# Attention stage of a four-stage kernel: plain 64-row scores, three score slots, side work spread over the key tiles, unrolled

## The chip, the cores and the metric

One core of a Trainium2 chip runs the whole program. The metric is the device time in microseconds (us) of one execution. Its engines are TensorE (PE for matmuls, PEld for its weight loads), VectorE (DVE), ScalarE (ACT), GpSimd (POOL) and SyncE (SP, which issues most of the DMAs).

## What is computed

Four residual layers over x of shape 4 x 1024 x 256, float32: a delta-rule linear attention, a mixture of 8 experts, a softmax attention, and a second mixture of experts. The change is in the third, cut here to what matters:

```python
# x: 4 x 1024 x 256, already layer-normalised; 16 heads of 64
q = jnp.einsum('bsd,hpd->bhsp', x, q_w) + q_b
k = jnp.einsum('bsd,hpd->bhsp', x, k_w) + k_b
v = jnp.einsum('bsd,hpd->bhsp', x, v_w) + v_b
scores = jnp.einsum('bhqp,bhkp->bhqk', q, k) / jnp.sqrt(jnp.float32(P))
attn = jax.nn.softmax(scores, axis=2)
ctx = jnp.einsum('bhqk,bhkp->bqhp', attn, v)
out = ctx.reshape(B, S, H * P) @ l_w.T + l_b
```

The softmax runs over axis 2, the queries, not the keys. So each key has its own maximum and its own sum, and the sum's reciprocal can be put on that key's row of v.

## The kernel before

Stages follow one another with a barrier between them: the delta layer, experts, `attention_layer` (line 1049), experts. The attention stage goes over 4 batches x 8 pairs of heads x 8 key tiles of 128 keys. For a key tile and a head the scores lie in PSUM as 128 keys x 1024 queries. VectorE takes each row's maximum and makes -max/8 of it (`maximum`, lines 1321 and 1323); ScalarE writes the exponential to `E` and sums it (`exponentials`, line 1232); VectorE turns the two heads' sums into reciprocals and scales the 128 x 64 tile of v (`scale_values`, lines 1330 and 1335). TensorE multiplies the scaled values with `E` and accumulates the context of both heads over the 8 key tiles in `mix`, the two heads in the two column halves of the array (`context`, line 1442). After the last key tile ScalarE copies `mix` to `CT` (line 1253).

Scores are made in split precision. Q and K are each kept as a rounded part and a remainder: ScalarE writes the rounded part out of PSUM (lines 1219 and 1225), VectorE the remainder (1297, 1305) and a copy of it into the other half of the partitions (1310). A score tile is then 4 matmuls of 128 rows for one head: parts KH and KL times two halves of the queries (`scores`, line 1431).

The next pair's projections are cut into six pieces: q in two halves of 512 tokens, k in two (line 1419), v in two (line 1414). `piece_of` puts them at key tiles 0, 1, 3, 4, 6 and 7, between the scores of the first and of the second head; tiles 2 and 5 have none. Pieces go through two PSUM banks. The scores have two slots of two banks, one for each head, and each waits for the exponential that last read its slot. TensorE's order within a tile is: scores of the next tile, head 0; piece; scores of the next tile, head 1; context of this tile. When the last pair of a batch is done, TensorE turns the next batch's normalised x (line 1390, copied by ScalarE at 1205), and then makes all 8 output tiles of the batch in one go, 128 matmul records (`output`, line 1454), to which VectorE adds the residual (1342). Each engine's program is a loop over batches with a loop over pairs inside (`over_pairs`, line 1120), with semaphore values counted in registers. SyncE fetches the q and k weights of a pair by slices of 128 KB (line 1149), x for the normalisation and for the residual, and stores the result (line 1178).

The tile's order on TensorE is these lines of `body`:

```python
scores(*after, 0, its)
for kind, q in piece_of(t, turn, end):
    project(kind, ...)
scores(*after, 1, its)
context(n, t)
```

Of the kernel before, what the change touches and what calls it, by code (L numbers as in the profile page):

```python
# [1048 lines left out]
def attention_layer(nc, consts, x, WqT, WkT, WvT, bq, bk, bv, WoT, bo, out):  # L1049
# [4 lines left out]

    QH = S // 512
    UNITS = 2 * TB
    held = []
    with ExitStack() as ctx:
# [3 lines left out]
        def sem(n):  # L1069
# [3 lines left out]
        score = [ctx.enter_context(nc.psum_tensor(f"at_score{i}", [P, S], F32)) for i in range(2)]  # L1073
        mix = ctx.enter_context(nc.psum_tensor("at_mix", [P, S], F32))
# [3 lines left out]
        wqk = sb("wqk", [P, 2, 2, KD, P])  # L1078
        wv = sb("wv", [P, KD, H * DH])
        wo = sb("wo", [P, HP, D])  # L1080
        b_q, b_k = sb("b_q", [P, HP]), sb("b_k", [P, HP])
# [10 lines left out]
        xT = sb("xT", [P, KD, S])  # L1092
        Q = sb("Q", [P, 2, 2, S], F32R)
        KH = sb("KH", [P, 2, 2, S], F32R)
        KL = sb("KL", [P, 2, 2, S], F32R)
        V = sb("V", [P, 2, TB, P])
        E = sb("E", [P, 4, S])
        top, ntop, esum, rsum = (sb(n, [P, 4]) for n in ("top", "ntop", "esum", "rsum"))
        Vs = sb("Vs", [P, 4, DH])
        CT = sb("CT", [P, HP, S])  # L1100

        const_in, eps_ok, x_in, r_in, res_ok, stored = map(sem, ("const_in", "eps_ok", "x_in", "r_in", "res_ok", "stored"))
        stats, moments, std_ok, rstd_ok, xn_ok, xT_ps, xT_ok = map(
            sem, ("stats", "moments", "std_ok", "rstd_ok", "xn_ok", "xT_ps", "xT_ok"))
        q_ps, qh_ok, ql_ok, k_ps, kh_ok, kl_ok, v_ps, v_ok = map(
            sem, ("q_ps", "qh_ok", "ql_ok", "k_ps", "kh_ok", "kl_ok", "v_ps", "v_ok"))
        s_ps, top_ok, ntop_ok, e_ok, rsum_ok, vs_ok, c_ps, ct_ok = map(
            sem, ("s_ps", "top_ok", "ntop_ok", "e_ok", "rsum_ok", "vs_ok", "c_ps", "ct_ok"))
        o_ps, y_ok = sem("o_ps"), sem("y_ok")
        late_in = sem("late_in")  # L1110
        w_in = [sem(f"w_in{u}") for u in range(2)]
        start_counts(nc, held)

        ALL_CONST = 16 * 3 + START
        ALL_LATE = 16 * 4 + START
# [4 lines left out]
        def over_pairs(eng, body):  # L1120

            def batch(b, last):
                with eng.Fori(0, HP // 2 - 1) as a2:
                    for u in range(2):
                        body(b, a2 * 2 + u, u, b * (HP // 2) + a2, False, False)
                body(b, HP - 2, 0, b * (HP // 2) + HP // 2 - 1, False, False)
                body(b, HP - 1, 1, b * (HP // 2) + HP // 2 - 1, not last, last)

            with eng.Fori(0, B - 1) as b:
                batch(b, False)
            batch(B - 1, True)

        def piece_of(t, turn, end):

            if end:
                return []
            if turn:
                return {3: [("q", 0), ("q", 1)], 5: [("k", 0), ("k", 1)], 7: [("v", 0), ("v", 1)]}.get(t, [])  # L1140
            return {0: [("q", 0)], 1: [("q", 1)], 3: [("k", 0)], 4: [("k", 1)], 6: [("v", 0)], 7: [("v", 1)]}.get(t, [])
# [4 lines left out]
        def _(sp):  # L1146
            def weights_of(a, parity):
                for i, wt in enumerate((WqT, WkT)):
                    sp.dma_start(wqk[:, parity, i], wt.rearrange("(k p) n -> p k n", p=P)[:, :, bass.ts(a, P)]
                                 ).then_inc(w_in[parity], 16)  # L1150

# [12 lines left out]
            def next_weights(n, a, parity):  # L1164
                sp.wait_ge(k_ps, n * 2 + 2 + START)
                weights_of(a, parity)

            def batch(b, last):
                with sp.Fori(0, HP // 2 - 1) as a2:
                    for u in range(2):  # L1170
# [12 lines left out]
            with sp.Fori(0, B - 1) as b:  # L1183
                batch(b, False)
# [350 lines left out]
```

## Time and profile before

| | |
|---|---|
| median of 3 runs | 3417.58 us (3416.83 to 3418.59) |
| the profiled execution | 3416.43 us |
| its span | 3414.6 us |
| granted TensorE clock, mean share of full speed | 0.942 |
| attention stage, first load to the next stage's first load | 1531.17 to 3171.53 us |

Times in the views are from the span's start. Busy time of PE counts a matmul record from its start to its modelled end, so records overlap in it. Every float32 matmul of the program leaves two records, one in the split-precision scores. In the timeline an entry such as "x8" merges eight records, and its duration is that of their union.

### The profile page before, as it was taken

What the parts mean: (1) busy time and instruction counts of PE and PEld (TensorE: products, weight loads), DVE (VectorE), ACT (ScalarE), POOL (GpSimd) and SP (SyncE); (2) the same over time, 40 slices, a digit from 0 to 9 for tenths busy, and PEclk for the clock granted to TensorE, in tenths of its full rate; (3) what the DMA queues carried; (4) which work ended last, traced back from release to release, by engine and by line L of the source; (5) the groups of instructions that cost most, each with busy time, mean ns of one, the idle gap of its engine ahead of it and who ended that gap; (6) DMA issues with size and microseconds to landing.
All of it is one profiled execution on the core that took longest, in us unless ns stands there. A gap on an engine that the chain in (4) does not pass through costs nothing. (4 is left out here: it accounts for less than half of the span.)

```text
span 3414.6 us, 77116 instructions
## 1 busy us (share of the span) xinstructions
PE 2929.7 (86%) x31640; PEld 1939.9 (57%) x31640; DVE 1975.7 (58%) x4452; ACT 1332.4 (39%) x2067; POOL 422.8 (12%) x268
## 2 busy tenths in 40 slices
PE   6899899989986569977999899998999989999538
PEld 4676676766765457764444544445444454445536
DVE  4665565655654422216777567784777757775311
ACT  2233233332321100005666456663666636664102
POOL 1222222122221421110000000000000000000041
PEclk9999999999998589998999999999999999999569
DMA  5323323233232422201000010000000000000513
GB/s 162 56 43 56 52 46 58 46 53 57 42 54 66 169 86 80 81 28 55 7 6 19 1 35 3 6 19 29 7 6 6 16 31 7 3 3 0 189 53 118
DMA packets 388804, 158.50 MB, mean 46 GB/s; under 512 B 286010, under 2 KB 377125, under 8 KB 388497
## 3 DMA queue, kind: packets, MB, share of 16 engines
q1 hardware_dynamic: 361746, 109.41, 14.3%
q10 hardware_dynamic: 20992, 33.56, 2.8%
q0 software_dynamic: 5760, 11.12, 1.0%
q8 instruction: 233, 3.82, 0.5%
q14 instruction: 73, 0.60, 0.1%
HBM read 94.33 MB, written 63.67 MB: 46 GB/s over the span
## 5 line engine op out<-in xcount | busy, mean ns | idle before, releaser
L1232 ACT ACTIVATE at_E<-at_score,at_ntop 128x1024 f32<-128x1024 f32 x512 | 571.1, 1116 | 653.5 <-DVE at_ntop L1323 643.2
L1321 DVE TENSOR_REDUCE at_top<-at_score 128x1 f32<-128x1024 f32 x512 | 625.8, 1222 | 139.6 <-PE at_score L1431 135.9
L1442 PE MATMUL at_mix<-at_E,at_Vs 128*64 128x512 f32 x2048 | 498.5, 608 | 35.8 <-DVE at_Vs L1335 35.6
L1431 PE MATMUL at_score<-at_Q,at_KH 128*128 128x512 f32 x1024 | 404.1, 476 | 81.6 <-ACT at_E L1232 56.8
L1431 PEld LDWEIGHTS at_score<-at_Q,at_KH 128*128 128x128 f32 x1024 | 164.2, 190 | 362.9 <-ACT at_E L1232 175.9
L1431 PE MATMUL at_score<-at_Q,at_KL 128*128 128x512 f32 x1024 | 322.5, 396 | 0.0
L1442 PEld LDWEIGHTS at_mix<-at_E,at_Vs 128*64 128x64 f32 x2048 | 124.5, 136 | 279.3 <-issue 217.3
L1419 PE MATMUL at_bank<-at_xT,at_wqk 128*128 128x512 f32 x512 | 239.8, 593 | 5.0 <-ACT at_xT L1205 2.6
L458 DVE TENSOR_TENSOR dl_part<-dl_TB,dl_blk 128x1 f32<-128x1 f32 (+14 forms) x480 | 150.4, 313 | 130.2 <-DMA dl_blk<-dl_g_blocks 120.1
L1431 PEld LDWEIGHTS at_score<-at_Q,at_KL 128*128 128x128 f32 x1024 | 193.6, 189 | 45.7
L1040 PE MATMUL m_bank<-m_w,m_hid 128*128 128x256 f32 (+1 forms) x896 | 198.4, 380 | 0.7 <-DVE m_hid L950 0.7
L355 ACT ACTIVATE dl_sq<-dl_low 128x1024 f32<-128x1024 f32 x32 | 32.8, 1024 | 424.8 <-PE dl_low L544 424.8
L1022 PE MATMUL m_bank<-m_rowsT,m_w 128*128 128x320 f32 (+1 forms) x768 | 179.8, 395 | 0.9 <-DVE m_rowsT L935 0.9
L1040 PEld LDWEIGHTS m_bank<-m_w,m_hid 128*128 128x128 f32 (+1 forms) x896 | 158.1, 178 | 38.0 <-issue 7.1
L1225 ACT ACTIVATE at_KH<-at_bank,at_b_k 64x512 fp32r<-64x512 f32 x256 | 174.2, 680 | 7.1 <-PE at_bank L1419 2.1
L1192 POOL TENSOR_TENSOR at_x_res<-at_x_res,at_b_o 128x2048 f32<-128x2048 f32 x4 | 18.2, 4547 | 1257.2 <-DMA at_x_res<-x 1226.5
L1022 PEld LDWEIGHTS m_bank<-m_rowsT,m_w 128*128 128x128 f32 x768 | 136.2, 195 | 42.8 <-DVE m_rowsT L935 1.6
L314 POOL TENSOR_TENSOR dl_T<-dl_TS,dl_cst 128x1024 f32<-128x1024 f32 x32 | 60.6, 1894 | 764.5 <-DMA dl_TS<-dl_t_blocks 764.5
L304 POOL TENSOR_TENSOR dl_B<-dl_G,dl_cst 128x1024 f32<-128x1024 f32 x64 | 149.3, 2354 | 39.4 <-DVE dl_G L442 39.4
L840 ACT ACTIVATE m_hid<-m_bank 128x320 f32<-128x320 f32 x64 | 28.0, 437 | 311.7 <-PE m_bank L1022 311.7
L544 PE MATMUL dl_low<-dl_wk,dl_xc 128*128 128x512 f32 x256 | 142.1, 706 | 2.6 <-DVE dl_PT L447 2.6
L1419 PEld LDWEIGHTS at_bank<-at_xT,at_wqk 128*128 128x128 f32 x512 | 96.0, 189 | 83.6 <-issue 73.6
(160 smaller groups left out, 4397.8 us busy)
## 6 DMA issues: line engine op xcount, KB each, us to landing
dl_g_blocks<-dl_G SPq DMA_DIRECT2D x64, 256.0 KB, 4.1
m_w<-L_ffn_W ACTq DMA_DIRECT2D x16, 1024.0 KB, 7.6
m_w<-L_ffn_w ACTq DMA_DIRECT2D x16, 1024.0 KB, 7.8
dl_t_blocks<-dl_TB SPq DMA_DIRECT2D x32, 256.0 KB, 2.7
m_x_all<-x SPq DMA_DIRECT2D x16, 512.0 KB, 8.4
slots<-dl_empty SPq DMA_DIRECT2D x25, 260.0 KB, 8.9
m_rows<-slots SPq DMA_DIRECT2D x8, 650.0 KB, 4.1
dl_x_ln<-L_attn_x SPq DMA_DIRECT2D x64, 64.0 KB, 3.8
```

Of the source, the lines that this page charges most:

```text
L304: pool.tensor_tensor(heads(dst[:, b % 2]), heads(G[:]), by_head(cst[:, C_LVL + l * C:C_LVL + (l + 1) * C]), ALU.mult).then_inc(done, 1)
L314: pool.tensor_tensor(heads(T16[:]).rearrange("p n (q c) -> p n q c", c=SUB), *on_diagonal(TS[:]), ALU.mult).then_inc(t16_ok, 1)
L458: dve.tensor_tensor(part[:, 0:t, 0:t], TB2[:, 0, 0:t, 0:t].rearrange("p s c -> p c s"), blk[:, 0:t, t].unsqueeze(1).broadcast_to([P, t, t] ...
L544: last = pe.matmul(c_ps[:, i], xc[:, b % NXC, k], wk[:, k, i * 512:(i + 1) * 512], start=(k == 0), stop=(k == KD - 1))
L1022: product = pe.matmul(bank[2 + n % 4][:, 0:half], w1[:, u, k, f * P:(f + 1) * P], rowsT[:, k, q * half:(q + 1) * half], start=(k == 0), st ...
L1040: product = pe.matmul(bank[6 + j % 2][0:rp, 0:D], hid[:, f, j * rp:(j + 1) * rp], w2[:, u, f], start=(f == 0 and not biased), stop=(f == F ...
L1225: act.activation(KH[HEAD[to], parity, h, cols], bank[q][HEAD[h]], ACT.Identity, bias=b_k[HEAD[h], bass.ds(a, 1)]).then_inc(kh_ok, 1)
L1232: act.activation(E[:, i % 4], score[h][:], ACT.Exp, scale=1.0 / 8.0, bias=ntop[:, i % 4:i % 4 + 1], accum_out=esum[:, i % 4:i % 4 + 1]).th ...
L1321: dve.tensor_reduce(top[:, i % 4:i % 4 + 1], score[h][:], AX.X, ALU.max).then_inc(top_ok, 1)
L1419: last = pe.matmul(bank[q][:], wqk[:, parity, 0 if kind == "q" else 1, k], xT[:, k, q * 512:(q + 1) * 512], start=(k == 0), stop=(k == KD ...
L1431: last = pe.matmul(score[h][:, q * 512:(q + 1) * 512], part[:, parity, h, t * P:(t + 1) * P], Q[:, parity, h, q * 512:(q + 1) * 512], star ...
L1442: last = pe.matmul(mix[HEAD[h], q * 512:(q + 1) * 512], Vs[:, i], E[:, i, q * 512:(q + 1) * 512], start=(t == 0), stop=(t == TB - 1))
```

## The change

All of it is in `attention_layer`. Q and K are kept once, in plain float32, with the two heads of a pair in the two halves of the partitions; the 1/8 and the bias are applied to q when it is copied out of PSUM, so the exponential has no scale, and the reduction gives the negated maximum at once. The scores are 4 float32 matmuls per key tile for both heads, each with 64 rows of K as weights and 512 columns of Q. PSUM holds a ring of three score slots of two banks and `mix`. Unit 2g + h (tile g, head h) uses slot (2g + h) mod 3; the slot left over, `spare(g)`, takes tile g's side work: a quarter of q or of k (256 tokens) and one key tile of v for the next pair, in every tile. In pair 5 of a batch each tile also turns one tile of the next batch's x, and in pair 0 of the next batch each tile makes one output tile of the batch before; the last batch's outputs are summed over 7 pairs within the last pair, and over the eighth after it. All q and k weights are loaded once, xT and CT are doubled, and all engines' programs are unrolled. `since(eng, s, n)` is a wait that is left out where n is not positive. The diff, cut to its core:

```diff
-        score = [ctx.enter_context(nc.psum_tensor(f"at_score{i}", [P, S], F32)) for i in range(2)]
-        bank = [ctx.enter_context(nc.psum_tensor(f"at_bank{i}", [P, 512], F32)) for i in range(2)]
+        ring = [ctx.enter_context(nc.psum_tensor(f"at_ring{i}", [P, 2, 512], F32)) for i in range(3)]
+        mix = ctx.enter_context(nc.psum_tensor("at_mix", [P, 2, 512], F32))
...
+        def spare(g):
+            return ring[(2 * g + 1) % 3]
...
+            for g in range(NG):
+                if g + 1 < NG:
+                    exponentials(g + 1, 0)
...
+                if n + 1 < NP:
+                    keep_chunk(n + 1, t, spare(g)[:, 0, 0:CH])
+                if turned:
+                    keep_turned(*turned, spare(g)[:, 0, CH:CH + KD * P])
+                if g + 1 < NG:
+                    exponentials(g + 1, 1)
...
+            def maximum(g, h):
+                i = (2 * g + h) % 4
+                dve.wait_ge(s_ps, 2 * g + h + 1)
+                since(dve, e_ok, 2 * (g - 2) + h + 1)
+                dve.tensor_reduce(ntop[:, i:i + 1], ring[(2 * g + h) % 3][:].rearrange("p i s -> p (i s)"), AX.X,
+                                  ALU.max, negate=True).then_inc(ntop_ok, 1)
...
+            for g in range(NG):
+                if g + 1 < NG:
+                    maximum(g + 1, 0)
+                    maximum(g + 1, 1)
+                turned, output = side(g)
+                if output:
+                    dve.wait_ge(o_ps, output_tiles(g))
+                if n + 1 < NP:
+                    keep_values(n + 1, t, spare(g)[:, 1, 0:P])
+                if output:
+                    add_residual(output[0], output[1], output_tiles(g), spare(g)[:, 1, P:P + D])
...
+                if g + 1 < NG:
+                    scale_values(g + 1)
...
+            def scores(g):
...
+                        pe.wait_ge(qk_ok, TB * done + (g - 2) % TB + 1)
+                        pe.wait_ge(v_ok, TB * done + (g - 2) % TB + 1)
...
+                since(pe, e_ok, 2 * (g - 1) + 1)
+                for q in range(2):
+                    for h in range(2):
+                        last = pe.matmul(ring[(2 * g + h) % 3][:, q], K[HEAD[h], n % 2, t * P:(t + 1) * P],
+                                         Q[HEAD[h], n % 2, q * 512:(q + 1) * 512], start=True, stop=True)
+                        if q == 1:
+                            last.then_inc(s_ps, 1)
...
+            def side_work(g):
...
+                pe.wait_ge(e_ok, 2 * g + 2)
+                if n + 1 < NP:
+                    pe.wait_ge(xT_ok, TB * ((n + 1) // HP + 1))
+                    chunk(n + 1, t, spare(g)[:, 0, 0:CH]).then_inc(qk_ps, 1)
+                    if turned:
+                        turn(*turned, spare(g)[:, 0, CH:CH + KD * P])
+                    values(n + 1, t, spare(g)[:, 1, 0:P]).then_inc(v_ps, 1)
+                if made:
+                    b, j, pairs = made
+                    pe.wait_ge(ct_ok, b * HP + len(pairs))
+                    output(b, j, pairs, spare(g)[:, 1, P:P + D]).then_inc(o_ps, 1)
...
+            for g in range(NG):
+                if g + 1 < NG:
+                    scores(g + 1)
+                side_work(g)
+                context(g)
+            pe.wait_ge(ct_ok, NP)
+            for j in range(TB):
+                output(B - 1, j, range(HP - 1, HP), bank[j][:, 0:D]).then_inc(o_ps, 1)
```

## Rows read from the trace of the kernel before

**Rows 1.** The page's first part: busy time and share of the span by engine.
```profile
PE 2929.7 (86%) x31640; PEld 1939.9 (57%) x31640; DVE 1975.7 (58%) x4452; ACT 1332.4 (39%) x2067; POOL 422.8 (12%) x268
```

**Rows 2.** The table of windows: stretch, its length, busy time of each engine, clock, DMA.
```profile
1575.90:1620.80 44.90, 42.16 (x177) 21.73 (x176) 35.06 (x70) 27.94 (x46) 0.00 (x0) 1.00 0.02 7
1941.80:2030.60 88.80, 80.91 (x346) 51.00 (x340) 47.74 (x94) 34.47 (x55) 4.55 (x1) 1.00 0.10 31
```

**Rows 3.** The timeline of TensorE in mid-stage: start, duration, engine, line, operation, tiles, count.
```profile
1944.97 27.89 PE L1454 MATMUL at_bank<-at_wo,at_CT 128*128 128x256 f32 x128 [1.86 <-ACT at_CT L1253]
...
1998.06 0.73 PE L1431 MATMUL at_score<-at_Q,at_KH 128*128 128x512 f32 x2
...
1999.09 1.88 PE L1419 MATMUL at_bank<-at_xT,at_wqk 128*128 128x512 f32 x4
...
2001.83 1.94 PE L1442 MATMUL at_mix<-at_E,at_Vs 128*64 128x512 f32 x8
...
2002.74 0.14 PEld L1442 LDWEIGHTS at_mix<-at_E,at_Vs 128*64 128x64 f32 x2 [0.29 <-issue]
...
2003.70 0.73 PE L1431 MATMUL at_score<-at_Q,at_KH 128*128 128x512 f32 x2
...
2010.47 1.95 PE L1414 MATMUL at_bank<-at_wv,at_xT 128*128 x16
...
2012.17 0.70 PE L1431 MATMUL at_score<-at_Q,at_KH 128*128 128x512 f32 x2
```

**Rows 4.** Groups of instructions by line and form: count, busy us, mean ns, idle before.
```profile
L1442 PE MATMUL at_mix<-at_E,at_Vs 128*64 128x512 f32 x2048 | 498.5, 608 | 35.8 <-DVE at_Vs L1335 35.6
L1431 PE MATMUL at_score<-at_Q,at_KH 128*128 128x512 f32 x1024 | 404.1, 476 | 81.6 <-ACT at_E L1232 56.8 <-DVE at_KL L1310 22.5 <-issue 0.6
...
L521 PE MATMUL dl_low<-dl_KQ 64*64 64x128 f32 x2048 | 71.1, 281 | 11.3 <-ACT dl_OT L392 8.6 <-issue 2.1 <-ACT dl_KQ L371 0.3
```

**Rows 5.** The timeline in the last pair, which has no projections.
```profile
3108.69 1.22 DVE L1321 TENSOR_REDUCE at_top<-at_score 128x1 f32<-128x1024 f32 x1
...
3109.94 0.15 DVE L1323 TENSOR_SCALAR at_ntop<-at_top 128x1 f32<-128x1 f32 x1
...
3111.45 1.12 ACT L1232 ACTIVATE at_E<-at_score,at_ntop 128x1024 f32<-128x1024 f32 x1
...
3112.69 0.17 DVE L1330 RECIPROCAL at_rsum<-at_esum 128x2 f32<-128x2 f32 x1 [1.27 <-ACT at_E L1232]
...
3113.22 1.22 DVE L1321 TENSOR_REDUCE at_top<-at_score 128x1 f32<-128x1024 f32 x1
```

**Rows 6.** The timeline at the stage's end.
```profile
3131.47 3.14 PE L1442 MATMUL at_mix<-at_E,at_Vs 128*64 128x512 f32 x8 [2.13 <-DVE at_Vs L1335]
...
3135.79 29.41 PE L1454 MATMUL at_bank<-at_wo,at_CT 128*128 128x256 f32 x128 [1.18 <-ACT at_CT L1253]
...
3165.69 0.39 SPq L1178 DMA_DIRECT2D x<-at_x_res  x1
...
3171.53 0.35 SPq L744 DMA_DIRECT2D m_cst<-consts  x1
```

**Rows 7.** The timeline at the stage's beginning.
```profile
1531.17 0.37 SPq L1152 DMA_DIRECT2D at_x_ln<-x  x1
...
1549.41 3.67 PE L1419 MATMUL at_bank<-at_xT,at_wqk 128*128 128x512 f32 x8 [0.88 <-ACT at_xT L1205]
...
1552.27 4.51 POOL L1192 TENSOR_TENSOR at_x_res<-at_x_res,at_b_o 128x2048 f32<-128x2048 f32 x1 [30.68 <-DMA at_wo<-L_attn_l_w]
...
1575.89 1.94 PE L1442 MATMUL at_mix<-at_E,at_Vs 128*64 128x512 f32 x8
```

**Rows 8.** Groups by line and form: copies and adds out of PSUM.
```profile
L1342 DVE TENSOR_TENSOR at_x_res<-at_bank,at_x_res 128x256 f32<-128x256 f32 x32 | 13.6, 424 | 108.8 <-PE at_bank L1454 108.8
...
L1205 ACT ACTIVATE at_xT<-at_bank 128x512 f32<-128x512 f32 x16 | 8.9, 597 | 3.0 <-PE at_bank L1390 3.0
L1253 ACT ACTIVATE at_CT<-at_mix 128x1024 f32<-128x1024 f32 x8 | 8.1, 1018 | 3.9 <-PE at_mix L1442 3.9
```

More of the change, by code:

```diff
@@ L1118, in attention_layer, with since, side, turned_tiles @@
         HEAD = [slice(0, DH), slice(DH, P)]
[L1120 to L1141, printed above, removed]
+        def since(eng, s, n):
+            if n > 0:
+                eng.wait_ge(s, n)
+        def spare(g):
+            return ring[(2 * g + 1) % 3]
+        def side(g):
+            n, t = g // TB, g % TB
+            b, a = n // HP, n % HP
+            turned = (b + 1, t) if a == TURN and b + 1 < B else None
+            output = None
+            if a == 0 and b > 0:
+                output = (b - 1, t, range(HP))
+            if n == NP - 1:
+                output = (b, t, range(HP - 1))
+            return turned, output
+        def turned_tiles(g):
+            return TB + sum(side(i)[0] is not None for i in range(g + 1))
+        def output_tiles(g):
+            return sum(side(i)[1] is not None for i in range(g + 1))
         block = ctx.enter_context(nc.Block())
@@ L1435, in context, with turn, chunk @@
-            def context(n, t):
-                pe.wait_ge(vs_ok, n * UNITS + 2 * t + 2 + START)
+            def turn(b, j, ps):
+                pe.wait_ge(xn_ok, TB * b + j + 1)
+                for k in range(KD):
+                    last = pe.transpose(ps[:, k * P:(k + 1) * P], xn[:, j, k * P:(k + 1) * P], ident[:])
+                last.then_inc(xT_ps, 1)
+            def chunk(n, i, ps):
+                b, a, cols = n // HP, n % HP, slice((i % 4) * CH, (i % 4 + 1) * CH)
+                w = wq if i < 4 else wk
+                for k in range(KD):
+                    last = pe.matmul(ps, w[:, k, a * P:(a + 1) * P], xT[:, b % 2, k, cols],
+                                     start=(k == 0), stop=(k == KD - 1))
+                return last
@@ new lines, in values, with output @@
+            def values(n, t, ps):
+                b, a = n // HP, n % HP
+                for k in range(KD):
+                    last = pe.matmul(ps, xT[:, b % 2, k, t * P:(t + 1) * P], wv[:, k, a * P:(a + 1) * P],
+                                     start=(k == 0), stop=(k == KD - 1))
+                return last
+            def output(b, j, pairs, ps):
+                for a in pairs:
+                    last = pe.matmul(ps, CT[:, b % 2, a, j * P:(j + 1) * P], wo[:, a],
+                                     start=(a == pairs[0]), stop=(a == pairs[-1]))
+                return last
@@ L1458, in body @@
-            def body(b, a, parity, twos, turn, end):
-                n = b * HP + a
-                for t in range(TB):
-                    after = (n, t + 1) if t + 1 < TB else (n + 1, 0)
-                    its = parity if t + 1 < TB else 1 - parity
-                    last = end and t == TB - 1
-                    if not last:
-                        scores(*after, 0, its)
-                    for kind, q in piece_of(t, turn, end):
-                        project(kind, b + 1 if turn else b, b, n + 1, 0 if turn else a + 1, 1 - parity, twos + parity, q)
-                    if not last:
-                        scores(*after, 1, its)
-                    context(n, t)
-                    if turn and t in (1, 2):
-                        turn_x(b + 1, 2 * t - 2)
-                        turn_x(b + 1, 2 * t - 1)
-                if turn or end:
-                    output(b, end)
```

446 lines of the change are left out of this document (167 added, 279 removed).

## Prediction

> **What bounds the kernel now.** I read the page first: TensorE is busy 86% of the span and nothing else comes near [rows 1], so the question is which part of TensorE's time in the attention stage goes away. The stage runs from 1531.2 (its first load) to 3171.5 us (the next stage's first load) [rows 6, 7], 1640.3 us. The chain of waits ends in the last expert stage, which the change leaves alone, so a stage's saving goes one for one into the span. The table of windows then gives a head pair's period: 44.9 us, TensorE 42.16 busy, VectorE 35.06, ScalarE 27.94; a turn of batch takes 88.8 us [rows 2]. Four batches of 8 head pairs with 8 key tiles each make 256 tiles, 5.61 us apiece in a regular pair.
>
> The timeline of TensorE shows what one tile costs when nothing is waited for [rows 3]. Tile at 1998.06: the first head's four score matmuls take 1.03 (to 1999.09); projection and second head's scores take 2.74 (to 2001.83); the context takes 1.87 (to the next scores at 2003.70). The context's weight loads run 0.14 and pause 0.29 (2002.74), so a step is 0.43; each holds two of its eight matmul records, four steps are 1.72, and 0.15 is the switch between kinds of matmul and the first load. A projection piece is four such steps alone, 1.72, which leaves 1.02 for the second head. Value pieces: 2010.47 to 2012.17, 1.70 for 16 matmuls. Demand per tile: 1.03 + 1.02 + 1.87 = 3.92, and six pieces a pair, 6 x 1.71 = 10.3: 41.6 us a pair. The other 3.3 us of 44.9 are stalls: the context waits for VectorE's scaled values, scores for ScalarE's exponential (the idle columns of [rows 4]). My reading is that two score slots and lumpy side work cause both.
>
> **The change, part by part.** (1) Scores. Before, eight split-precision matmuls of 128 rows per tile, 2.05 us. After, four plain float32 ones of 64 rows, two records each, the two heads in different row halves of the array and different banks. No row shows a 64 x 128 tile. Lower bound: full overlap of the halves, as the context's column halves have it: four steps of 0.43 = 1.72. Upper bound: none, 8 x 0.43 = 3.44. The nearest row is the delta stage's 64*64 matmul with 128 columns, four tiles in turn, two of them row halves: 2048 in 71.1 us, 35 ns each, while an unpacked one of 128 columns takes 1.70/16 = 106 ns [rows 3, 4]. That is threefold packing, impossible if row halves took turns. I take 1.72.
>
> (2) Switches. Tile shapes now go score, side work, context: three switches per tile instead of two. The price is the 0.15 above, so scores with their switch are 1.87; the context stays 1.87.
>
> By the Trainium skill ("TensorEngine Tiling (Array Packing)", Key Properties) changing the tiling mode, not just the tile, drains TensorE; rival B is that rule as a mechanism of this kernel. The Trainium skill ("TensorE: Matmul & The Clock Gate", Single matmul latency) puts the part of one warm matmul beyond its columns at 398/2.4 = 166 ns; an estimate from these, if each of three switches cost that on top of the 0.15, is 0.5 us a tile and 123 us in all. The trace speaks against so much, since its 0.15 is a whole switch.
>
> (3) Side work: one quarter-projection (four records of 256 columns) and one value tile (four of 128) in every tile. Output matmuls of 256 columns cost 27.89/128 = 0.218 [rows 3]; so 4 x 0.218 + 4 x 0.106 = 1.30, against the old average of 10.3/8 = 1.29: the same work, spread evenly. With a switch of 0.15: 1.45.
>
> Sum of a regular tile: 1.87 + 1.45 + 1.87 = 5.19, taken as **5.2 us**. That is the old demand, 5.2, so all gain in the tiles is from stalls, and I have to show that they go. Count from the end of a score group: both heads' scores are there at 0.1. VectorE: maxima 1.22 each [rows 5], the negation being part of the reduction (the 0.15 us instruction at 3109.94 goes), done at 1.35 and 2.6. ScalarE: first exponential from 1.4, result with its sum 1.2 later (3111.45 to the reciprocal at 3112.69), at 2.6. ScalarE then copies the projection quarter: 128x512 takes 597 ns and 128x1024 1018 [rows 8], so 256 columns about 0.39, to 2.9; second exponential to 4.1; reciprocal and scaling 0.53 (3112.69 to 3113.22 [rows 5]), to 4.7. VectorE's value tile (below the 0.42 of a 128x256 add [rows 8], about 0.3) fits before the exponential ends. Next scores need the first exponential (2.6), the copied quarter (2.9) and values (3.0), while TensorE reaches them at 1.45 + 1.87 = 3.3. The next context needs 4.7 and comes at 6.7. The loop VectorE-ScalarE-VectorE closes at about 4.7; in the last pair, where no side work runs, the same loop is seen at 4.53 (3108.69 to 3113.22 [rows 5]). So TensorE sets 5.2 with 0.3 to 0.5 of slack at the tightest place.
>
> (4) The steps between first context starts: before, 1575.89 to 3131.47, 1555.6 us [rows 6, 7]. After: 247 tiles x 5.2 = 1284.4. Outputs of a batch ride in the next batch's first pair, 16 x 0.218 = 3.49 in each of 24 tiles, 83.7; TensorE pays for them wherever they are. Turning x adds two transposes to 24 tiles: at least two records of 128 columns, 0.21, at most those and two more switches, 0.51; I take 0.4, 9.6 in all. The last pair has no projections but 14 output matmuls a tile: 1.87 + 3.05 + 0.15 + 1.87 = 6.94, seven times 48.6, and 5.1 for the last, which makes no scores. Sum 1431.4: **124.2 saved**. Statistics and normalisation, one 256-column operation a tile, at about the 0.42 of such an add, and one small one, fall into VectorE's wait for the second exponential; without that cover they would cost some 0.6 x 48 = 29. ScalarE's two table loads per turn stay, three times.
>
> (5) The end: before, 3131.47 to 3171.53, 40.1 us: context, a copy of 1.02, 128 output matmuls in 29.41, the store 5.84 [rows 6, 8]. Only 16 outputs are left there: 1.94 + 1.2 + 3.5 + 0.45 + 5.84 = 12.9. **27.2 saved.**
>
> (6) The beginning: before, 44.7 us to the first context, 18.2 of it up to the first projection (1531.17 to 1549.41) and 26.5 of projections with their copies in two banks in turn [rows 7]. Now eight quarters go into eight banks: 32 records x 0.218 = 7.0, values 32 x 0.106 = 3.4, scores 1.9; then maximum and exponential 2.5, second scores and side work 3.3: 18.1, and 1 to 2 more for statistics and single turns ahead of them, 38 in all: **6.7 saved**. Full q and k weights come in place of slices, 1.5 MB more. All loads, 5.2 MB, had landed when GpSimd began at 1552.27 [rows 7], 0.25 MB/us, so the late ones arrive by 1554, needed at 1558. Between 0 (if they are late) and 9 saved.
>
> (7) SyncE drops two 128 KB loads a pair and their wait; nothing was queued on them that TensorE needed. GpSimd gets one tiny multiply, hidden under the loads. The unrolled program drops counter arithmetic on the sequencers; the unrolled delta stage keeps 35 ns a matmul [rows 4], so fetching costs nothing seen.
>
> Total: 124.2 + 27.2 + 6.7 = 158.1. The profiled execution took 3416.43 (span 3414.6 and 1.8 around it), 1.15 below the median of 3417.58, which is within the runs' own spread. 3416.4 - 158.1 = 3258 us.
>
> **Rivals.** A. A wait takes the old stalls' place: the slack of 0.3 at the score hand-over (ScalarE's quarter copy stands between the exponentials) is used up, and the 0.36 a tile stay: + 247 x 0.36 = 89, 3347. For it: every hop of the loop adds 0.04 to 0.1; against: the loop of 4.53 in the last pair. B. Going into the row-halved form waits out a matmul's whole tail: its record is 608 ns at steps of 430 [rows 4], 0.18 more a tile: 247 x 0.18 = 44, 3302. Against it the 0.15 of the switches seen. C, the other side: row halves of 128 columns take turns. The score group is 3.44, 1.72 more x 256 = 440: **3698**, slower. It decides from 0.62 us per group (158/256), a group of more than 2.5. Against it rows 4. D. The change does not do what it says: halves overlap in part and slack goes, the stage ends where it was, within 20 us of 3416. E. The new switches hide behind the queue of loaded weights and cost nothing, 5.2 - 0.3 = 4.9 a tile: - 74, 3184.
>
> **How the numbers follow.** Forecast (3215 to 3290) 0.60, B 0.11, A 0.13, E 0.04, C 0.07, D 0.05 (0.01 faster, 0.02 same, 0.02 slower). A measurement of this kernel tells about 0.2%, 7 us, from no change. Faster 0.89, same 0.02, slower 0.09. The likeliest case gives 3258; the range takes in A, B and the bounds of the beginning on either side of the forecast, and leaves out C, D and E, 0.16, and some of the forecast's own tail: 3213 to 3350.
>
> **What would show it.** Right: tiles 5.1 to 5.35 us apart; score records in pairs that start together, a group of 1.7 to 1.9; TensorE idle under 2% in a regular pair; the negation gone from VectorE; pairs of about 69 us at each batch's start and none of 88; 16 outputs at the end. Wrong: a score group above 2.5, or TensorE waiting in every tile for ScalarE's quarter or VectorE's scaled values (A), or gaps of 0.3 at each change of kind (B).

## The result, and the profile after

The changed kernel takes **3272.37 us** (median of 4 runs, 3268.74 to 3275.95) against 3418.09 of the kernel before (4 runs of the same comparison): a ratio of 0.958, 95% interval 0.9565 to 0.9595, 4.2% faster. The forecast was 3258, in a range of 3213 to 3350. The profiled execution took 3275.95 with a span of 3274.2, so span against span 140.4 us are saved, where 158.1 were forecast.

The page's first part of the kernel after, to be laid beside [rows 1]:

```profile
PE 2920.0 (89%) x32152; PEld 1862.0 (57%) x32152; DVE 1661.4 (51%) x3756; ACT 1152.2 (35%) x1955; POOL 422.3 (13%) x269
```

TensorE is as busy as before in microseconds (2929.7, now 2920.0), while the span is 140 shorter. VectorE gave up 314 us and ScalarE 180. Neither engine was near full, but what stands in VectorE's queue still decides how long TensorE waits; the point on stalls below shows it. Windows of the kernel after: a regular pair, the eight tiles with outputs of a batch's first pair, the whole stage from its first load to the next stage's first load; and for the last of these the same stretch of the kernel before.

```profile
1609.13:1651.45 42.32, 42.32 (x193) 19.64 (x192) 25.08 (x49) 22.22 (x42) 0.00 (x0) 1.00 0.00 1
...
1901.85:1971.82 69.97, 69.97 (x322) 42.70 (x321) 28.33 (x56) 24.74 (x46) 0.00 (x0) 1.00 0.00 1
...
1529.66:3031.12 1501.46, 1476.03 (x6720) 728.33 (x6720) 851.22 (x1677) 733.79 (x1356) 18.32 (x5) 0.99 0.04 12
```

```profile
1531.17:3171.53 1640.36, 1486.13 (x6208) 807.19 (x6208) 1163.90 (x2373) 914.41 (x1468) 18.19 (x4) 0.98 0.05 15
```

The stage went from 1640.36 to 1501.46 us, 138.9 of the 140.4; the other 1.5 lie ahead of it, in work that the change leaves alone. In it TensorE's busy time fell by only 10.1 us. The other 129 are time in which it waited: 154.2 of the 1640 before, 25.4 of the 1501 now. A regular pair is 42.32 us long with TensorE busy for all 42.32; before it was 44.90 with 42.16 [rows 2].

The timeline of two tiles in mid-stage, all engines, that answers to [rows 3, 5]:

```profile
1700.02 0.47 ACT L1189 ACTIVATE at_Q<-at_ring,at_b_q 128x256 f32<-128x256 f32 x1
...
1700.93 1.99 PE L1368 MATMUL at_ring<-at_Q,at_K 64*128 64x512 f32 x8
...
1702.85 1.13 PE L1331 MATMUL at_ring<-at_xT,at_wq 128*128 128x256 f32 x4
1702.95 2.35 DVE L1261 TENSOR_REDUCE at_ntop<-at_ring 128x1 f32<-128x1024 f32 x2 [0.72 <-PE at_ring L1368]
...
1703.82 0.61 PE L1338 MATMUL at_ring<-at_wv,at_xT 128*128 128x128 f32 x4
1704.21 1.12 ACT L1198 ACTIVATE at_E<-at_ring,at_ntop 128x1024 f32<-128x1024 f32 x1 [2.63 <-DVE at_ntop L1261]
...
1704.35 1.94 PE L1398 MATMUL at_mix<-at_E,at_Vs 128*64 128x512 f32 x8
...
1705.31 0.46 ACT L1189 ACTIVATE at_Q<-at_ring,at_b_q 128x256 f32<-128x256 f32 x1
...
1705.67 1.11 ACT L1198 ACTIVATE at_E<-at_ring,at_ntop 128x1024 f32<-128x1024 f32 x1
...
1706.22 1.13 PE L1368 MATMUL at_ring<-at_Q,at_K 64*128 64x512 f32 x4
```

Read TensorE's starts: scores 1700.93, side work 1702.85, context 1704.35, the next scores 1706.22. The steps are 1.92, 1.50 and 1.87, and the tile is 5.29 us with no bracket of idle time on a TensorE line. The bracket of 2.63 on ScalarE's first exponential and that of 0.72 on VectorE's maxima say who waits now. The quarter of q for the tile ends at 1700.49 (1700.02 + 0.47) and the scores start at 1700.93: this is the tightest hand-over. The maxima begin 0.10 after TensorE has turned from the scores to the side work, the first exponential 1.26 later, the quarter copy 1.10 after that.

The groups of the stage by line and form (count, busy, mean ns, idle before them), to be laid beside [rows 4, 8]:

```profile
L1368 PE MATMUL at_ring<-at_Q,at_K 64*128 64x512 f32 x2048 | 510.3, 617 | 5.0 <-ACT at_E L1198 2.6 <-ACT at_Q L1189 1.9 <-DVE at_V L1255 0.4
L1398 PE MATMUL at_mix<-at_E,at_Vs 128*64 128x512 f32 x2048 | 495.9, 605 | 0.1
...
L1189 ACT ACTIVATE at_Q<-at_ring,at_b_q 128x256 f32<-128x256 f32 x128 | 59.5, 465 | 2.5 <-PE at_ring L1331 2.5
```

TensorE's idle time before scores went from 81.6 to 5.0 us, before the context from 35.8 to 0.1. The beginning (first load, first scores, first context) and the end (last context, the last 16 outputs, the store, the next stage's load), to be laid beside [rows 6, 7]:

```profile
1529.66 0.36 SPq L1141 DMA_DIRECT2D at_x_ln<-x  x1
...
1557.11 1.99 PE L1368 MATMUL at_ring<-at_Q,at_K 64*128 64x512 f32 x8 [0.39 <-DVE at_V L1255]
...
1566.81 1.94 PE L1398 MATMUL at_mix<-at_E,at_Vs 128*64 128x512 f32 x8
...
3018.10 1.94 PE L1398 MATMUL at_mix<-at_E,at_Vs 128*64 128x512 f32 x8
...
3021.16 2.86 PE L1344 MATMUL at_ring<-at_wo,at_CT 128*128 128x256 f32 x12 [1.12 <-ACT at_CT L1204]
...
3025.37 0.36 SPq L1159 DMA_DIRECT2D x<-at_x_res  x1
...
3031.12 0.35 SPq L744 DMA_DIRECT2D m_cst<-consts  x1
```

The beginning is 37.15 us (44.72 before), the end 13.02 (40.06 before), and what lies between the first and the last context start is 1451.29 (1555.58 before).

### The profile page after: what moved, and what is told of

The parts are those of the page before. It is cut to its first block and busy times, and to the rows that moved or that the text cites. A ratio compares the mean times of both kernels' runs of the same rounds, so it can differ in the third digit from the quotient of the medians.

```text
span 3274.2 us, 75243 instructions
## 1 busy us (share of the span) xinstructions
PE 2920.0 (89%) x32152; PEld 1862.0 (57%) x32152; DVE 1661.4 (51%) x3756; ACT 1152.2 (35%) x1955; POOL 422.3 (13%) x269
## 5 line engine op out<-in xcount | busy, mean ns | idle before, releaser
L1198 ACT ACTIVATE at_E<-at_ring,at_ntop 128x1024 f32<-128x1024 f32 x512 | 570.2, 1114 | 726.4 <-DVE at_ntop L1261 726.4
L1261 DVE TENSOR_REDUCE at_ntop<-at_ring 128x1 f32<-128x1024 f32 x512 | 602.9, 1219 | 238.5 <-PE at_ring L1368 238.5
L1368 PE MATMUL at_ring<-at_Q,at_K 64*128 64x512 f32 x2048 | 510.3, 617 | 5.0 <-ACT at_E L1198 2.6
L1368 PEld LDWEIGHTS at_ring<-at_Q,at_K 64*128 64x128 f32 x2048 | 176.7, 186 | 333.2 <-issue 148.8
L1268 DVE RECIPROCAL at_rsum<-at_esum 128x2 f32<-128x2 f32 x256 | 42.1, 165 | 301.4 <-ACT at_E L1198 301.4
L1338 PEld LDWEIGHTS at_ring<-at_wv,at_xT 128*128 128x128 f32 x1016 | 150.6, 191 | 11.7
L1338 PE MATMUL at_ring<-at_wv,at_xT 128*128 128x128 f32 x1016 | 153.6, 274 | 0.0
L1331 PEld LDWEIGHTS at_ring<-at_xT,at_wq 128*128 128x128 f32 x512 | 87.0, 189 | 102.3 <-issue 95.6
L1331 PE MATMUL at_ring<-at_xT,at_wq 128*128 128x256 f32 x512 | 144.0, 404 | 0.6 <-ACT at_xT L1180 0.6
L1331 PEld LDWEIGHTS at_ring<-at_xT,at_wk 128*128 128x128 f32 x504 | 85.5, 189 | 100.6 <-issue 94.0
```

The lines of the kernel that those rows point to most:

```text
L1198: act.activation(E[:, i], ring[(2 * g + h) % 3][:].rearrange("p i s -> p (i s)"), ACT.Exp, bias=ntop[:, i:i + 1], accum_out=esum[:, i:i + ...
L1261: dve.tensor_reduce(ntop[:, i:i + 1], ring[(2 * g + h) % 3][:].rearrange("p i s -> p (i s)"), AX.X, ALU.max, negate=True).then_inc(ntop_ok, 1)
L1331: last = pe.matmul(ps, w[:, k, a * P:(a + 1) * P], xT[:, b % 2, k, cols], start=(k == 0), stop=(k == KD - 1))
L1338: last = pe.matmul(ps, xT[:, b % 2, k, t * P:(t + 1) * P], wv[:, k, a * P:(a + 1) * P], start=(k == 0), stop=(k == KD - 1))
L1368: last = pe.matmul(ring[(2 * g + h) % 3][:, q], K[HEAD[h], n % 2, t * P:(t + 1) * P], Q[HEAD[h], n % 2, q * 512:(q + 1) * 512], start=True ...
```

## The experiments

The theory: the split-precision scores and the plain ones cost TensorE the same, so the tiles gain stalls alone; those go because of the third slot and because side work is spread evenly; the row halves of the array must overlap for any of it. The rivals: one of the two would do, or the cheaper VectorE work did it (of that, e3 tests the negation alone; no run puts the remainders back), or the missing 14 to 18 us is a wait and not a price of TensorE's own. Each edit below is made to the changed kernel. The stage in the last column is the stretch from its first load to the next stage's, from the profiled execution; it leaves out the few us by which the work ahead of the stage differs from run to run.

| run | median us | ratio to before (95%) | tile us | stage us |
|---|---|---|---|---|
| the change | 3272.37 | 0.958 (0.9565 to 0.9595) | 5.29 | 1501.5 |
| e1 | 3273.74 | 0.9591 (0.9563 to 0.9619) | 5.30 | 1503.2 |
| e2 | 3444.4 | 1.0085 (1.0062 to 1.0109) | 6.06 | 1673.5 |
| e3 | 3274.57 | 0.9596 (0.9577 to 0.9615) | 5.29 | 1503.3 |
| e4 | 3282.09 | 0.9611 (0.9588 to 0.9634) | 5.29 | 1508.7 |
| e5 | 3231.29 | 0.946 (0.9443 to 0.9476) | 5.085 | 1459.0 |
| e6 | 3186.24 | 0.9328 (0.9304 to 0.9351) | 4.90 | 1417.8 |
| e7 | 3330.2 | 0.9746 (0.9727 to 0.9765) | 11.23 for two | 1564.1 |
| e8 | 3251.33 | 0.9507 (0.9484 to 0.9531) | 5.22 | 1480.1 |
| e9 | 3706.66 | 1.0872 (1.0831 to 1.0913) | 7.00 | 1939.3 |

The kernel before had medians of 3412.32 (beside e1 to e4), 3415.69 (e5 to e8) and 3412.25 (e9).

**e1, the two heads one after the other.** The two loops of the scores change places, so that head 0's four records lie ahead of head 1's.

```diff
-                for q in range(2):
-                    for h in range(2):
+                for h in range(2):
+                    for q in range(2):
```

> The changed kernel with the score matmuls in another order: both halves of the queries for head 0, then both for head 1, instead of the heads in turn. Same matmuls, same data. Theory (the row halves overlap because heads alternate, and the tile is bound by TensorE): only the matmuls at the border between the heads overlap, so a score group takes 3.0 to 3.44 us instead of 1.92, a regular tile 6.4 to 6.8 instead of 5.29, about 248 tiles: 3545 to 3650 us. This is the price that rival C would have had. Rival (the queue overlaps different row halves in any order): group 1.9, time 3272 as before.

Measured 3273.74. In the timeline of e1 the scores start at 1701.39 and the side work at 1703.31:

```profile
1701.39 1.99 PE L1368 MATMUL at_ring<-at_Q,at_K 64*128 64x512 f32 x8
1703.31 1.13 PE L1331 MATMUL at_ring<-at_xT,at_wq 128*128 128x256 f32 x4
```

The group is 1.92, as in the change. My theory, that the halves overlap only if the heads alternate in the program, fell: they overlap in either order.

**e2, two slots.** Scores of head h always go to slot h, side work to the third; the ring is gone, and each score group waits for both exponentials of the tile before (the kernel before made each head wait for its own alone).

```diff
         def spare(g):
-            return ring[(2 * g + 1) % 3]
+            return ring[2]
...
-                since(pe, e_ok, 2 * (g - 1) + 1)
+                since(pe, e_ok, 2 * (g - 1) + 2)
...
-                        last = pe.matmul(ring[(2 * g + h) % 3][:, q], K[HEAD[h], n % 2, t * P:(t + 1) * P],
+                        last = pe.matmul(ring[h][:, q], K[HEAD[h], n % 2, t * P:(t + 1) * P],
```

> The changed kernel with two score slots, one per head, and the third slot given to side work alone; the side work stays evenly spread. The next scores then wait for the exponential of both heads. Theory (the third slot lets the next scores start after the first head's exponential, which is why the old stalls went): after a score group 0.1 + two maxima 2.36 + copy of the chunk between the exponentials + second exponential 1.2, 3.9 to 4.0 in all, before the next group of 1.92 can start, so 5.85 to 6.05 us a tile instead of 5.29; the 24 tiles with outputs and the last pair have cover and don't change; 216 x 0.55 to 0.75 = 120 to 160 more: 3392 to 3435. Rival (the even spreading alone removed the stalls): within 10 us of 3272.

Measured 3444.4, 9 above the upper end of what was expected, and 0.85% slower than the kernel before (0.62 to 1.09%). The timeline and the group of e2:

```profile
1742.17 1.99 PE L1368 MATMUL at_ring<-at_Q,at_K 64*128 64x512 f32 x8 [0.70 <-ACT at_E L1198]
...
1745.60 1.94 PE L1407 MATMUL at_mix<-at_E,at_Vs 128*64 128x512 f32 x8
1748.23 1.99 PE L1368 MATMUL at_ring<-at_Q,at_K 64*128 64x512 f32 x8 [0.70 <-ACT at_E L1198]
```

```profile
L1368 PE MATMUL at_ring<-at_Q,at_K 64*128 64x512 f32 x2048 | 510.2, 613 | 161.7 <-ACT at_E L1198 161.3 <-DVE at_V L1255 0.4
```

Scores start 6.06 us apart in a regular tile, with the same bracket: 0.70 idle, released by the exponential; the output tiles have none. Over the stage that is 161.7 us against 5.0. In the new order the third slot is worth 0.77 a tile, 172 us of the stage, more than the whole gain of the change. That is not the price of two slots in the old order, which let head 0's scores start after head 0's exponential.

**e3, the negation apart.** The maximum goes into a tile of its own, and a VectorE instruction multiplies it by -1, as before the change.

```diff
-                                  ALU.max, negate=True).then_inc(ntop_ok, 1)
+                                  ALU.max).then_inc(top_ok, 1)
+                dve.wait_ge(top_ok, 2 * g + h + 1)
+                dve.tensor_scalar(ntop[:, i:i + 1], top[:, i:i + 1], -1.0, None, ALU.mult).then_inc(ntop_ok, 1)
```

> The changed kernel with the negation of the maximum as an instruction of its own again (about 0.15 us on VectorE after each maximum, and the wait between them). Theory (TensorE sets the tile, VectorE has 0.3 us or more of slack): no change, 3272 within 6 us, tiles still 5.29. Rival (the VectorE-ScalarE loop is at the edge): 0.15 to 0.3 us a tile in 216 tiles, + 32 to 65, 3304 to 3337.

Measured 3274.57, tile 5.29. The instruction is there, 512 times at 154 ns in the stage's groups:

```profile
L1265 DVE TENSOR_SCALAR at_ntop<-at_top 128x1 f32<-128x1 f32 x512 | 78.7, 154 | 17.6
```

VectorE is busy 27.71 us a pair instead of 25.08, and the time does not move: the slack took it. The negation inside the reduction earned nothing here. It is a quarter of the 10 us a pair by which VectorE's work fell; the rest, the remainders and their copies, is not tested by it.

**e4, outputs of the last batch in one go.** The last pair has no outputs; all 128 records come after the last context.

```diff
-            if n == NP - 1:
-                output = (b, t, range(HP - 1))
...
-                output(B - 1, j, range(HP - 1, HP), bank[j][:, 0:D]).then_inc(o_ps, 1)
+                output(B - 1, j, range(HP), bank[j][:, 0:D]).then_inc(o_ps, 1)
```

> The changed kernel with all 128 output matmuls of the last batch after its last context, as in the kernel before, instead of 112 of them inside the last pair. Theory (in the last pair TensorE is bound by these outputs, 7.0 us a tile, and without them the VectorE-ScalarE loop sets 4.5 to 4.6): the last pair shrinks by 8 x 2.4 = 19, the end grows by 112 x 0.216 = 24, so + 5: 3277, range 3271 to 3284. Rival (outputs inside the pair are hidden and cost nothing): + 24, 3296.

Measured 3282.09, in a wide spread (3271.03 to 3285.48); its stage is 7.3 us longer than that of the change, all of it from the last pair on. The last pair of e4:

```profile
2981.24 1.99 PE L1366 MATMUL at_ring<-at_Q,at_K 64*128 64x512 f32 x8 [0.74 <-ACT at_E L1196]
...
2985.83 1.99 PE L1366 MATMUL at_ring<-at_Q,at_K 64*128 64x512 f32 x8 [0.74 <-ACT at_E L1196]
```

Its tiles are 4.6 us, with 0.74 of waiting in each, where the change has tiles of 7.0 with outputs and no wait. So of the 27 us saved at the stage's end, all but some 7 had been moved into the last pair.

**e5, side work in column halves.** Every projection, value and output matmul is cut into two of 64 columns of weights, in the two column halves of the array like the context, so that a tile has two forms of matmul and not three.

```diff
                 for k in range(KD):
-                    last = pe.matmul(ps, w[:, k, a * P:(a + 1) * P], xT[:, b % 2, k, cols],
-                                     start=(k == 0), stop=(k == KD - 1))
+                    for h in range(2):
+                        last = pe.matmul(ps[HEAD[h]], w[:, k, a * P + h * DH:a * P + (h + 1) * DH], xT[:, b % 2, k, cols],
+                                         start=(k == 0), stop=(k == KD - 1))
```

> The changed kernel with every side matmul (projection chunk, values, outputs) split into two column halves of the array, each with half of the weights' columns, in turn, as the context's are. The same products and the same streaming time if the halves overlap; the change of tile form between side work and context goes. Theory (a change of form costs about 0.1 to 0.15 us where it stands in TensorE's chain, and TensorE sets the tile): 5.29 falls to 5.15 to 5.2, x 247, 22 to 35 less: 3237 to 3250. Rival 1 (changes of form cost nothing beyond the first load): 3272 within 5. Rival 2 (halves of short matmuls, 128 columns with twice as many loads, don't pack): side work 1.9 to 2.6 instead of 1.50, + 100 to + 270.

Measured **3231.29**, 6 below the lower end of what was expected, and faster than both kernels. One tile of e5:

```profile
1701.19 1.99 PE L1371 MATMUL at_ring<-at_Q,at_K 64*128 64x512 f32 x8
1703.11 1.08 PE L1332 MATMUL at_ring<-at_xT,at_wk 128*64 128x256 f32 x8
1704.02 0.61 PE L1340 MATMUL at_ring<-at_wv,at_xT 128*64 128x128 f32 x8
1704.46 1.89 PE L1401 MATMUL at_mix<-at_E,at_Vs 128*64 128x512 f32 x8
1706.28 1.13 PE L1371 MATMUL at_ring<-at_Q,at_K 64*128 64x512 f32 x4
```

The steps are 1.92, 1.35 and 1.82, and the tile is 5.09, 0.20 less than in the change. Halved matmuls do not stream faster: an output tile stands 3.45 us above a regular one here (8.54 less 5.09) and 3.46 in the change (8.75 less 5.29), and it differs by 16 output records of 256 columns, halved here and whole there. So the 0.20 lies at the borders: 0.14 where the change of form is gone (the values' step is 0.44 instead of 0.53, the context's 1.82 instead of 1.87), and 0.06 in the quarter right behind the scores (0.91 instead of 0.97), where a change remains and the first weights are half as wide.

e5 prices the change of form the other way round too. The matmuls that turn x stay whole in it, so they put two more changes into the halved side work. A tile with turning takes 5.61 in e5 (contexts at 1766.33 and 1771.93), 0.52 above its regular tile, and 5.51 in the change, 0.22 above: 0.30 for two changes, 0.15 each.

**e6, side work cut short.** From the third pair on the projection and value matmuls have 8 columns instead of 256 and 128, and ScalarE's copies of them are kept with a scale of 0: the q, k and v of those pairs are left out, their hand-overs stay.

```diff
+                    if n > 1:
+                        cols = slice((i % 4) * CH, (i % 4) * CH + 8)
...
+                    wide = P if n < 2 else 8
```

> The changed kernel with the side matmuls of all pairs from the third on cut to 8 columns (projections of q, k and v are left out but for 8 columns, and the copies multiply by 0 and add the bias); ScalarE's and VectorE's copies stay as long as they are. TensorE's work in a regular tile falls by about 1.2 us, to 4.1. It asks what bounds the tile next. Theory (the loop maximum, exponential, scaling closes at 4.65 with the chunk's copy in it): 4.6 to 4.75 us a tile, about 208 x 0.6 + 24 output tiles x 1.2 = 150 less: about 3120 (3105 to 3135). Rival (nothing else is near, TensorE still sets it): 4.1 a tile, 3272 - 232 x 1.2 = 2994.

Measured 3186.24: 66 us above the 3120 expected, and 51 above the upper end. The timeline of e6, TensorE, its weight loads and ScalarE:

```profile
1746.20 1.99 PE L1372 MATMUL at_ring<-at_Q,at_K 64*128 64x512 f32 x8
...
1748.12 0.61 PE L1334 MATMUL at_ring<-at_xT,at_wk 128*128 128x8 f32 x4
...
1749.11 1.94 PE L1402 MATMUL at_mix<-at_E,at_Vs 128*64 128x512 f32 x8
...
1750.58 0.46 ACT L1192 ACTIVATE at_K<-at_ring,at_b_k 128x256 f32<-128x256 f32 x1
...
1751.10 0.30 PEld L1372 LDWEIGHTS at_ring<-at_Q,at_K 64*128 64x128 f32 x4 [0.94 <-ACT at_K L1192]
```

Two things came out differently. Four matmuls of 8 columns, eight records, still take 0.99 us (1748.12 to 1749.11). And the tile of 4.90 is not TensorE's 4.78 but a loop: scores 1.92, 0.10 to the maximum, 1.26 to the exponential, 1.10 to ScalarE's copy of 0.46, which ends at 1751.04, and scores at 1751.10. So the tightest place binds at 4.90, and the change, at 5.29, has 0.39 of slack there.

**e7, side work in lumps.** Even tiles carry two tiles' quarters and values, odd ones none (except where a tile also turns x or makes an output).

```diff
+        def pieces(g):
...
+            return [(t, 0), (t + 1, 1)] if t % 2 == 0 else []
...
-                    chunk(n + 1, t, spare(g)[:, 0, 0:CH]).then_inc(qk_ps, 1)
+                    for i, at in pieces(g):
+                        chunk(n + 1, i, spare(g)[:, 0, at * CH:(at + 1) * CH]).then_inc(qk_ps, 1)
```

> The changed kernel, three slots kept, with side work in lumps: in the 25 pairs without turning and without outputs, an even tile does two chunks and two value tiles and an odd tile none. Theory (even spreading matters by itself, because a tile without side work ends before the next exponential): a pair of tiles takes 1.92 + 2.8 + 1.87 + 1.87 + a stall of 0.7 + 1.92 = 11.1 instead of 10.58, + 0.25 to 0.3 a tile in 200 tiles, + 50 to 60: 3322 to 3332. Rival (three slots absorb the lumps, and the odd tile saves a change of form): 10.4 a pair of tiles, - 14: 3258.

Measured 3330.2, as the theory expected. The timeline of e7 over two tiles:

```profile
1702.69 1.99 PE L1381 MATMUL at_ring<-at_Q,at_K 64*128 64x512 f32 x8 [0.77 <-ACT at_E L1211]
1704.61 1.99 PE L1344 MATMUL at_ring<-at_xT,at_wq 128*128 128x256 f32 x8
...
1707.42 1.94 PE L1413 MATMUL at_mix<-at_E,at_Vs 128*64 128x512 f32 x8
1709.29 1.99 PE L1381 MATMUL at_ring<-at_Q,at_K 64*128 64x512 f32 x8
1711.21 1.08 PE L1413 MATMUL at_mix<-at_E,at_Vs 128*64 128x512 f32 x4
```

Here the context follows the scores at once in the odd tile, and the scores after it wait 0.77 for the exponential. With three slots and plain scores but lumpy side work a pair takes 44.9 us, what it took before the change [rows 2]. That the two agree is chance: e7 leaves four tiles of eight without side work, the kernel before left two. Over the program e7 is still 2.5% faster than the kernel before.

**e8, scores in the old form.** Q and K are kept rounded, and a group is eight single-record matmuls of 128 rows and 512 columns, as many as the split-precision scores had. The remainders are left out and the two heads mixed: the scores are other numbers at the old TensorE price.

```diff
-        Q = sb("Q", [P, 2, S])
-        K = sb("K", [P, 2, S])
+        Q = sb("Q", [P, 2, S], F32R)
+        K = sb("K", [P, 2, S], F32R)
...
+                for h in range(2):
+                    for part in range(2):
+                        for q in range(2):
+                            last = pe.matmul(ring[(2 * g + h) % 3][:, q], K[:, n % 2, t * P:(t + 1) * P],
+                                             Q[:, n % 2, q * 512:(q + 1) * 512], start=part == 0, stop=part == 1)
```

> The changed kernel with score matmuls of the old form: eight of 128 rows per tile with one record each, in the rounded format, 4 per head, on rounded q and k in place of parts and remainders (so each head's scores mix both heads; the extra copies that split precision needs are left out). TensorE's time for the old form in the new order. Theory (the score form gave TensorE nothing, and all the gain in the tiles is stalls that went): scores 1.98 instead of 1.92, the change of form ahead of the side work goes, 5.2 to 5.25 a tile: 3250 to 3265. Rival (the plain 64-row form is faster in itself): 5.4 or more a tile, 3300 or more.

Measured 3251.33, inside the expected range and 21 us (0.64%) below the change; its stage is 21.4 us shorter. Of e8:

```profile
1700.90 2.11 PE L1369 MATMUL at_ring<-at_Q,at_K 128*128 128x512 f32 x8
1702.85 1.02 PE L1331 MATMUL at_ring<-at_xT,at_wq 128*128 128x256 f32 x4
```

The group itself is 1.95 (1.92 in the change), but the side work after it, with no change of form ahead of it, takes 1.40 instead of 1.50. For TensorE alone the plain 64-row scores are 0.07 a tile dearer than the old form. What they bring is elsewhere: without remainders VectorE has 25.08 us of work a pair and not 35.06. e8 leaves the remainders out too; the old form with them, in the new order, was not run, and so what their going is worth is not measured.

**e9, one row half.** Head 1's scores use head 0's K and Q, in the same row half; head 1's own scores are left out.

```diff
-                        last = pe.matmul(ring[(2 * g + h) % 3][:, q], K[HEAD[h], n % 2, t * P:(t + 1) * P],
-                                         Q[HEAD[h], n % 2, q * 512:(q + 1) * 512], start=True, stop=True)
+                        last = pe.matmul(ring[(2 * g + h) % 3][:, q], K[HEAD[0], n % 2, t * P:(t + 1) * P],
+                                         Q[HEAD[0], n % 2, q * 512:(q + 1) * 512], start=True, stop=True)
```

> The changed kernel with both heads' score matmuls in the same row half of the array: head 1 reads head 0's rows of K and Q, so head 1's scores are left out and head 0's stand twice. The same eight records of 64 rows and the same weight loads per tile, but nothing can overlap. The run with the heads apart kept its pairs, so this is the run that prices the overlap. Theory (each record streams 0.43 and one row half takes its records one after the other): a score group of 3.5 to 3.65 instead of 1.92, 6.9 to 7.0 us in a regular tile, 8.7 in the last pair, 10.4 in an output tile; 255 x 1.6 to 1.72 = 408 to 440 more, 3680 to 3712 us, which is rival C of the prediction. Rival (two records share something other than the row half, and run together anyway): 3272.

Measured 3706.66. Of e9:

```profile
1702.46 3.70 PE L1368 MATMUL at_ring<-at_Q,at_K 64*128 64x512 f32 x8
1706.09 1.13 PE L1331 MATMUL at_ring<-at_xT,at_wk 128*128 128x256 f32 x4
```

The group takes 3.63, 1.71 more than with both halves. This is rival C as a kernel. Its price was 440 us on top of the forecast; e9 takes 434 more than the change. Over the stage it is 437.8 us for 256 tiles, 1.71 each.

## Why the prediction was right or wrong, point by point

The direction, the kind of gain (waits and not work) and the time within the range were as predicted. What the prediction gave as the cause of the old waits leaves a part out, one price of the sum was too low, one bottleneck was placed wrongly, and the total saved was overstated by 17.7 of 158.1 us (11%), with errors of both signs in it.

- **Scores, 1.72 and a switch: confirmed in kind.** Row halves with 128 columns overlap fully (1.92 with the first load and the switch, forecast 1.87), and e9 shows what they would have cost in turn. e8 confirms that the scores' form gave TensorE nothing.
- **The price of a switch, 0.15: this step failed in size.** It was read off the context, where it still holds (1.87). Going into the scores costs 0.20 over four steps of 0.43 (1.92), and the side work 0.20 over its 1.30 (1.50). The tile is 5.29 instead of 5.20; over 247 tiles that is 22.2 us, more than the whole miss. e5 is the test: it takes one change of form away and gets 0.20 a tile back, 0.14 of it at the border that went; its turning tiles pay 0.15 for each change put in. e8 takes away the one ahead of the side work and gets 0.10 back there. How each excess divides between the change of form and the first weight load was not separated.
- **All gain in the tiles is stalls: right.** A pair gained 44.90 - 42.32 = 2.6 us, the 3.3 of stalls less 0.7 for the dearer switches.
- **Two slots and lumps cause the stalls: incomplete.** In the new order both remedies are needed: with two slots e2 is slower than the kernel before, with lumps e7 has a pair of 44.9. But both runs leave the remainders out, and the trace of the kernel before has a third cause that the prediction did not name. Its context at 2006.67 waits 0.84:

```profile
2003.53 1.53 DVE L1305 SCALAR_TENSOR_TENSOR at_KL<-at_bank,at_b_k,at_KH 64x512 fp32r<-64x512 f32 x2 [0.18 <-issue]
...
2004.40 0.19 ACT L1232 ACTIVATION_READ_ACCUMULATOR at_E<-at_score,at_ntop 128x1 f32 x1
...
2005.09 0.87 DVE L1310 CAST at_KL<-at_KL 64x512 fp32r<-64x512 f32 x2
...
2006.00 0.17 DVE L1330 RECIPROCAL at_rsum<-at_esum 128x2 f32<-128x2 f32 x1
...
2006.67 1.94 PE L1442 MATMUL at_mix<-at_E,at_Vs 128*64 128x512 f32 x8 [0.84 <-DVE at_Vs L1335]
```

  The sums of both heads are there at 2004.59, but VectorE is at the remainders of K and their copies until 2005.96, so the reciprocal starts 1.4 late, and the scaled values and the next maximum after it. In the pair of [rows 2] TensorE has four waits, of 0.83, 0.82, 0.83 and 0.27, and ahead of each a remainder in VectorE's queue holds a reciprocal back by 0.6 to 1.4. The changed kernel has no remainders; the prediction's count of the new loop rightly has none either, but it gives them no part in the stalls. How much of the 3.3 us they made is open: no run puts them back.
- **Slack of 0.3 to 0.5 at the score hand-over: right, 0.39 by e6.** But which loop binds next was placed wrongly. I had written that the loop VectorE-ScalarE-VectorE closes at about 4.7; e6 shows that the loop through ScalarE's quarter copy, which I had costed in the same paragraph and then left out of the bound, closes at 4.90. The quarter copy took 0.46 (0.39 forecast), the values 0.28 (0.3).
- **Negation: right that it goes, and worth nothing,** as e3 shows.
- **Outputs and turning.** An output adds 3.46 to a tile (3.49 forecast); its tiles are 8.75 us and the eight of a batch's first pair 69.97 (about 69 forecast). Turning adds 0.22 and not 0.4, at the lower bound of 0.21, 4.3 us less in all. The last pair's tiles are 7.00 (6.94).
- **End 12.9 forecast, 13.0 measured; beginning 38 forecast, 37.15 measured.** The full weight loads were not late: the first scores at 1557.11 waited 0.39 for values and for no transfer. Of the end's 27 us e4 shows that only some 7 are a gain; the prediction's own sum had it so, as it paid 3.05 for outputs in each tile of the last pair.
- **The sum.** First to last context 1451.3 against 1431.4 forecast, +19.9: the tiles +22.2, turning -4.3, outputs and last pair -0.3, and +2.3 left. These lie in the pair behind each batch's first, in tiles of 5.45 and 6.16, 5.96 and 5.90 us: there GpSimd adds the output bias to the residual (4.52 us from 1983.06 the first time), and VectorE's two scalings of the values, 0.42 elsewhere, take 2.64, 2.29 and 2.23, so that scores wait. That the one slows the other is a reading of the trace and was not tested. With +0.1 of the end, -0.85 of the beginning and -1.5 ahead of the stage this makes +17.7.

On the rivals: A (a wait in the stalls' place) did not come, with 5.0 us of idle before scores in the whole stage. B, 0.18 a tile more on going into the scores, is nearest to what was missing: 0.09 a tile, also at changes of form, but only 0.05 of it at the place that B names and the rest at the side work. By the Trainium skill ("TensorEngine Tiling (Array Packing)", Key Properties) a change of the tiling mode drains TensorE, and e5 agrees that a change has a price, 0.15 to 0.20 us. The estimate of 0.5 us a tile from "TensorE: Matmul & The Clock Gate" (Single matmul latency) of the Trainium skill did not come: with three changes the tile is 0.09 above the forecast. C is refuted by 1.92 and e9, D by the result, E by the same 5.29.

## What to carry to other kernels

First ask of a rewritten kernel whether its bounding engine works less or waits less: here 10 of 139 us were work and the rest waits. A third score slot and an even spread of side work were both needed to be rid of them in the new order (without the slot the kernel is no faster than before, without the spread it keeps 2.5 of its 4.2%), and work that went from the queue of an engine far from full may have done much of it. So before you name the cause of a wait, read what the engine that ends it was doing until then. Price a change of matmul form by each pair of forms that occurs and not by one, and if two neighbours can share a form, let them, even with twice the instructions (e5: 1.3% faster than the change). When you compute the slack of a pipeline, close every loop through every instruction queued on the same engine, the small copy between two long operations too.

## What the runs showed of the hardware that was not expected

- Matmuls in different row halves overlap even where all of one half's records stand ahead of the other's in the program: e1's group is 1.92, as with alternating heads; e9's, both in one half, 3.63.
- Very short float32 matmuls are no cheaper than their place in line: eight records of 8 columns (weights of 128 columns) take 0.99 us, 0.12 each with the change of form, where 128 columns take 0.106 each in a stream of one form [rows 3]. In both streams each record has 128 columns of weights of its own.
- Float32 matmuls cut into two column halves of 64 cost no more than whole ones: the 16 output records of 256 columns add 3.46 to a tile in the change, and cut in halves they add 3.45 in e5.
